# A scan stage whose C rows come by DMA, with three PSUM banks for B, the D term on TensorE and the output finished one chunk later

## The chip, the cores and the metric

The kernel runs on one core of one Trainium2 chip. The metric is the device time of one execution in microseconds. Before the change it is 2940.07 us, the median of three runs (2939.89 to 2944.61).

## The reference

Six sublayers follow one another on x (4 x 1024 tokens, width 256): a mixture of experts, attention, the mixture again, a second kind of mixture with gelu, a selective scan, and that second mixture again. Only the scan is changed. Cut to what matters, with n running over 16 states and d over 256 channels:

```python
x_dbl = einsum('bld,kd->blk', x, x_proj_w)            # 64 low-rank columns, 16 of B, 16 of C
delta, Bmat, Cmat = split(x_dbl, [64, 80])
delta = softplus(einsum('blr,dr->bld', delta, dt_proj_w) + dt_proj_b)
deltaA = exp(einsum('bld,dn->bldn', delta, -exp(A_log)))
deltaB_u = einsum('bld,bln->bldn', delta * x, Bmat)
h = deltaA_t * h + deltaB_u_t                          # over the 1024 tokens of a batch
y_t = einsum('bdn,bn->bd', h, Cmat_t)
y = y + x * D                                          # and this is added to the residual
```

## The kernel before

The six stages run one after the other, each a block with its own program for every engine, joined by semaphores; x stays in SBUF. The scan stage is `scan_mixer` (L1851 to L2328). It cuts the 4096 tokens into 8 chunks of 512. A batch is two chunks, so that an even chunk starts from zero and an odd one from the 32 last values of the chunk before (`state`). The channels are two halves, m = 0 and 1, of 128 partitions. With 16 states a chunk is 32 **slots**, s = 2n + m, and a **pair** is the two slots of a state n.

For each pair:

- PE spreads row n of B over 128 partitions, and row n of C likewise (`spread`, L2267 and L2269: a selection matrix `pick_bc` times `bcT`, three bfloat16 parts of B and C on 96 partitions). B goes to one of two banks `b_ps`, C to the one bank `c_ps`.
- ACT copies C to `c_bc` (L2176), then makes the decays `exp(delta * a)` of two slots (L2180).
- DVE multiplies `du` with B twice (`drives`, L2019; m = 0 into the bank `drive0`, m = 1 in place into B's bank) and runs the recurrence twice (`scans`, L2032). The order in `state_pair` is scan of m = 0, drive of m = 1, drive of the next pair's m = 0, scan of m = 1.
- POOL multiplies h with C (`hc`, L2115) and, in even chunks, keeps the last column (L2111).
- PE adds `hc` into `y_ps` with the identity (`collect`, L2276).

`h`, `decay` and `hc` are rings of four slots, so ACT can be up to four slots ahead of DVE. B's bank of state n is free when the second scan of n is over; `spread` of state n + 2 stands in PE's queue at slot 2n, behind the wait for just that scan (`s_h`), and the drive that needs it comes after the scan and a drive of the following pair.

Beside the pairs each chunk prepares the next: DVE takes the norm's statistics (after n = 1), POOL their power, ACT applies it (slot 10), PE turns it (`turn_half`, slots 7 and 8), ACT keeps the halves, PE makes the 64 low-rank rows (`project_low`, slot 12, two fp32 matmuls with 512 columns) and B and C (`project_bc`, slots 13 and 14). DVE splits B and C in three parts (`split_bc`, n = 8), PE makes the steps (`steps`, slot 17) and turns the parts (slot 21). ACT adds the bias and takes exp and log (slots 23 to 26; two table loads), DVE ends the softplus (`soft`, L2007, after n = 12 and 13), POOL makes `du` (slots 27 and 28). Two shared banks, `misc`, hold all of this in turn.

At a chunk's end DVE, which is one pair ahead, waits until all 32 `hc` are added, makes `y_out = x*D + y_ps` (`out`, L2048), PE turns it into the shared banks (`turn_out`, L2287), and DVE adds both halves to x (`add`, L2057). Chunks 0 to 5 are three turns of a hardware loop over two chunks; 6 and 7 are written out.

## Time and profile before

| what | value |
|---|---|
| median of three runs | 2940.07 us |
| the profiled execution | 2944.86 us |
| its span in the profile | 2943.1 us |
| the scan stage in it | about 1958 to 2559 us |
| granted TensorE clock, mean of the span | 0.937 |

The profiled execution took 1.76 us more than its span and lies 4.8 us above the median. All positions below are microseconds from the start of its span. PE is TensorE's matmul, PEld its weight load, DVE VectorE, ACT ScalarE, POOL GpSimd and SP SyncE, which here issues the transfers. A group's row gives the number of instructions, their busy time and the mean of one in ns, then the idle time of the engine just before them and what ended it. In a timeline `[1.07 <-DVE a_h L2032]` is idle time and its releaser. One fp32 matmul of this kernel is two matmul records.

### The profile page before, as it was taken

What the parts mean: (1) busy time and instruction counts of PE and PEld (TensorE: products, weight loads), DVE (VectorE), ACT (ScalarE), POOL (GpSimd) and SP (SyncE); (2) the same over time, 40 slices, a digit from 0 to 9 for tenths busy, and PEclk for the clock granted to TensorE, in tenths of its full rate; (3) what the DMA queues carried; (4) which work ended last, traced back from release to release, by engine and by line L of the source; (5) the groups of instructions that cost most, each with busy time, mean ns of one, the idle gap of its engine ahead of it and who ended that gap; (6) DMA issues with size and microseconds to landing.
All of it is one profiled execution on the core that took longest, in us unless ns stands there. A gap on an engine that the chain in (4) does not pass through costs nothing. (4 is left out here: it accounts for less than half of the span.)

```text
span 2943.1 us, 44702 instructions
## 1 busy us (share of the span) xinstructions
PE 2566.3 (87%) x12888; PEld 1660.0 (56%) x12888; DVE 2070.6 (70%) x4112; ACT 1460.4 (50%) x2742; POOL 771.5 (26%) x734
## 2 busy tenths in 40 slices
PE   6999988599999998699996999976777777599997
PEld 5888855244444443588885777752323233277775
DVE  4656668667777773366664688748888888867775
ACT  3233323166666667133332667645555555356664
POOL 1011000023333333101001122106666666611120
PEclk9999999599999999699998999988988888889999
DMA  4212126422222221211210111110000000011012
GB/s 157 65 51 63 62 72 198 95 67 75 68 70 70 69 73 35 95 62 47 68 59 18 58 58 58 38 31 1 1 0 0 0 0 1 1 58 58 29 58 86
DMA packets 128301, 160.07 MB, mean 54 GB/s; under 512 B 20673, under 2 KB 83073, under 8 KB 127825
## 3 DMA queue, kind: packets, MB, share of 16 engines
q1 hardware_dynamic: 128176, 158.60, 18.2%
q8 instruction: 55, 0.90, 0.1%
q14 instruction: 70, 0.57, 0.1%
HBM read 131.91 MB, written 26.25 MB: 54 GB/s over the span
## 5 line engine op out<-in xcount | busy, mean ns | idle before, releaser
L1676 DVE TENSOR_REDUCE a_max_of<-a_a 128x1 f32<-128x512 f32 (+3 forms) x608 | 382.9, 660 | 135.0 <-PE a_a L1756 80.0
L1604 ACT ACTIVATE a_probs<-a_b 128x512 f32<-128x512 f32 (+3 forms) x768 | 334.8, 498 | 145.8 <-PE a_b L1768 113.8
L2115 POOL TENSOR_TENSOR a_hc<-a_h,a_c_bc 128x512 f32<-128x512 f32 x256 | 324.7, 1272 | 103.0 <-DVE a_h L2032 93.5
L759 DVE SCALAR_TENSOR_TENSOR a_hid<-a_u,a_gelu_b,a_gate_bc 128x512 f32<-128x512 f32 x320 | 237.0, 744 | 123.2 <-ACT a_u L934 98.2
L374 ACT ACTIVATE a_silu<-a_x 128x512 f32<-128x512 f32 x160 | 95.6, 597 | 458.7 <-PE a_x L464 458.7
L2276 PE MATMUL a_y<-a_hc,w_ident 128*128 128x512 f32 x512 | 293.0, 678 | 12.5 <-POOL a_hc L2115 11.6
L233 DVE TENSOR_TENSOR a_prod<-a_silu,a_x 128x512 f32<-128x512 f32 x160 | 110.0, 688 | 234.2 <-PE a_x L470 232.9
L934 ACT ACTIVATE a_u<-a_u,w_f_b 128x512 f32<-128x512 f32 x336 | 220.4, 656 | 105.3 <-PE a_u L1034 103.8
L1752 PE MATMUL a_a<-a_k_stack,a_q_stack 96*128 96x512 bf16 (+3 forms) x768 | 236.0, 346 | 38.1 <-DVE a_k_stack L1723 23.2
L1768 PE MATMUL a_b<-a_q_stack,a_k_stack 99*128 99x512 bf16 (+3 forms) x768 | 199.4, 334 | 12.1 <-ACT a_probs L1604 7.0
L2176 ACT ACTIVATE a_c_bc<-a_c 128x512 f32<-128x512 f32 x128 | 76.3, 596 | 249.4 <-POOL a_hc L2115 173.7
L1558 POOL TENSOR_SCALAR_AFFINE_SELECT a_probs<-a_probs 128x512 f32<-128x512 f32 x128 | 81.6, 638 | 421.6 <-ACT a_probs L1604 421.6
L1034 PE MATMUL a_u<-a_gelu_h_hi,f_w_lo 128*128 128x512 f32 x336 | 182.7, 544 | 10.6 <-DVE a_hid L759 10.0
L483 PE MATMUL a_acc<-f_down_lo,a_hid_hi 128*128 128x256 f32 x640 | 181.1, 283 | 7.3 <-DVE a_hid_lo L244 6.8
L1752 PEld LDWEIGHTS a_a<-a_k_stack,a_q_stack 96*128 96x128 bf16 x768 | 73.1, 99 | 200.1 <-DVE a_max_of L1676 144.0
L483 PE MATMUL a_acc<-f_down_hi,a_hid_hi 128*128 128x256 f32 x640 | 179.7, 281 | 0.0
L483 PE MATMUL a_acc<-f_down_hi,a_hid_lo 128*128 128x256 f32 x640 | 179.2, 280 | 0.0
L767 DVE TENSOR_TENSOR a_hid_lo<-a_hid,a_hid_hi 128x512 fp32r<-128x512 f32 x224 | 177.4, 792 | 2.0 <-ACT a_hid_hi L930 1.4
L2276 PEld LDWEIGHTS a_y<-a_hc,w_ident 128*128 128x128 f32 x512 | 101.7, 215 | 125.8 <-POOL a_hc L2115 90.9
L2180 ACT ACTIVATE a_decay<-a_delta,a_a_neg 128x512 f32<-128x512 f32 x256 | 172.4, 712 | 0.1
L1778 PE MATMUL a_o<-a_probs,a_v_group 128*32 128x512 f32 (+3 forms) x1536 | 164.4, 500 | 1.3 <-POOL a_probs L1558 1.2
L930 ACT ACTIVATE a_hid_hi<-a_hid 128x512 fp32r<-128x512 f32 x224 | 140.3, 626 | 48.9 <-DVE a_hid L759 44.5
(246 smaller groups left out, 6125.8 us busy)
## 6 DMA issues: line engine op xcount, KB each, us to landing
a_gate_bc<-gate_rows SPq DMA_DIRECT2D x288, 256.0 KB, 4.4
qk_parts<-a1i_parts SPq DMA_DIRECT2D x96, 128.0 KB
v_rows<-a1i_v_pad SPq DMA_DIRECT2D x8, 1024.0 KB, 5.3
a_v_group<-v_rows SPq DMA_DIRECT2D x16, 512.0 KB, 4.4
a_inv_wide<-den_rows SPq DMA_DIRECT2D x64, 128.0 KB, 2.6
a_q_stack<-qk_parts SPq DMA_DIRECT2D x32, 192.0 KB, 3.0
a_k_stack<-qk_parts SPq DMA_DIRECT2D x96, 64.0 KB, 3.0
a_k_stack<-qk_parts SPq DMA_DIRECT2D x32, 192.0 KB, 3.2
```

What stands on the lines that cost most here:

```text
L483: last = pe.matmul(acc[:, t, :], hs[j][:, r, t * P:(t + 1) * P], w["down"][i][:, u, :], start=(u == 0 and t % 2 == 0 and i == 1), stop=(u ...
L759: dve.scalar_tensor_tensor(out=out, in0=act_out, scalar=gelu_b1[:, u:u + 1], in1=gate_bc[:, e, :], op0=ALU.subtract, op1=ALU.mult).then_in ...
L767: dve.tensor_tensor(hid_lo[:, r, :], hid[:, r, :], hid_hi[:, r, :].bitcast(F32), ALU.subtract).then_inc(s_lo, 1)
L934: act.activation(u_ps[:, u % 3, :], u_ps[:, u % 3, :], ACT.Gelu, bias=w["b1"][:, u:u + 1]).then_inc(s_gelu, 1)
L1034: last = pe.matmul(u_ps[:, u % 3, :], w[weight][:, u, :], h[:, par, :], start=start, stop=stop)
L1604: act.activation(probs[:, j % 2, h, lo:hi], b_ps[:, n % 3, lo % HALF:(hi - 1) % HALF + 1], ACT.Exp, scale=float(T) ** -0.5).then_inc(s_exp, 1)
L1676: dve.tensor_reduce(max_of[:, lo // HALF, heads[0]:heads[-1] + 1, i], a_ps[:, n % 2, 0:len(heads) * (hi - lo)].rearrange("p (h k) -> p h k ...
L1752: last = pe.matmul(a_ps[:, n % 2, at:at + hi - lo], qs[par][0:QK_ROWS, h, i * P:(i + 1) * P], ks[par][0:QK_ROWS, h, lo:hi], start=True, st ...
L1768: pe.matmul(b_ps[:, n % 3, at:at + hi - lo], ks[par][:, h, j * P:(j + 1) * P], qs[par][:, h, lo:hi], start=True, stop=True).then_inc(s_B, 1)
L2115: pool.tensor_tensor(hc[:, s % 4, :], h[:, s % 4, :], c_bc[:, (s // 2) % 2, :], ALU.mult).then_inc(s_hc, 1)
L2180: act.activation(decay[:, s % 4, :], delta[:, par, m, :], ACT.Exp, scale=a_neg[:, m, s // 2:s // 2 + 1]).then_inc(s_decay, 1)
L2276: pe.matmul(y_ps[:, m, :], const["ident"][:, :], hc[:, s % 4, :], start=(s < 2), stop=(s >= SLOTS - 2)).then_inc(s_y, 1)
```

## The change

Only `scan_mixer` and what feeds it change.

- **C.** Its 16 rows are computed with the low-rank product (`project_low` now gives 80 rows, in two steps at slots 18 and 19) and kept in `low[64:80]`. SP stores them to device memory (`c_rows`), waits for that, and spreads each row over 128 partitions into a ring of eight buffers `c_ring` (256 KB each, one per state). PE's C product, ACT's copy and `c_ps` are gone; POOL waits for the transfer.
- **B.** `b_ps` has three banks; `spread` of state n + 3 stands at slot 2n. The next chunk's first three stand at slots 28 to 30. `split_b` and the parts are half as wide.
- **D.** PE adds `diag(D)` times x to `y_ps` as the first matmul of each half of a chunk.
- **Output.** ACT copies `y_ps` to `y_out` (`keep_y`, at slot 4 of the next chunk), PE turns it at slots 4 and 5, DVE adds it after n = 4 and 5.
- The preparation moves a little later: `split_b` to n = 9, `soft` to n = 13 and 14, exp and log both to slot 29, the `du` to slots 28 and 30; the first drive of a chunk waits for one `du` instead of two. The four loops are written out.

```diff
         SLOTS = KD * STATES
...
+        RING = 8
+        LEAD = 3
...
-        c_bc = sb("c_bc", [P, 2, CH])
+        c_ring = sb("c_ring", [P, RING, CH])
...
-        b_ps = psum("b", [P, 2, CH])
+        b_ps = psum("b", [P, LEAD, CH])
         drive0 = psum("drive0", [P, CH])
-        c_ps = psum("c", [P, CH])
         y_ps = psum("y", [P, KD, CH])
...
+            for c in range(CHUNKS):
+                sp.wait_ge(s_act, used_act(c - 1 if c else None, LOW))
+                sp.dma_start(c_rows[c % 2], low[RANK:RANK + STATES, :]).then_inc(s_crow, 16)
+                sp.wait_ge(s_crow, 16 * (c + 1))
+                for n in range(STATES):
+                    i = c * STATES + n
+                    if i >= RING:
+                        sp.wait_ge(s_hc, 4 + 2 * (i - RING) + 2)
+                    sp.dma_start(c_ring[:, i % RING, :], c_rows[c % 2, n].partition_broadcast(P)).then_inc(s_c[i % RING], 16)
...
+                i = c * STATES + n
+                if n == 0:
+                    dve.wait_ge(s_du, 2 * c + m + 1)
                 if m == 0:
-                    if n == 0:
-                        dve.wait_ge(s_du, 2 * c + 2)
-                    dve.wait_ge(s_b, c * STATES + n + 1)
+                    dve.wait_ge(s_b, i + 1)
...
-            def out(c, par):
-
-                dve.wait_ge(s_y, c * SLOTS + SLOTS + 4)
-                for m in range(KD):
-                    last = dve.scalar_tensor_tensor(out=y_out[:, m, :], in0=xnT[:, par, m, :], scalar=w["D"][:, m:m + 1],
-                                                    in1=y_ps[:, m, :], op0=ALU.mult, op1=ALU.add)
-                last.then_inc(s_yout, 1)
-
...
+                    if c and n in (4, 5):
+                        add(c - 1, n - 4)
                     if not last:
                         if n == 1:
                             norm_stats(c + 1)
-                        if n == 8:
-                            split_bc(c, par)
-                        if n in (12, 13):
-                            soft(c + 1, 1 - par, n - 12)
+                        if n == 9:
+                            split_b(c)
+                        if n in (13, 14):
+                            soft(c + 1, 1 - par, n - 13)
                 if not last:
...
-            with dve.Fori(0, CHUNKS // 2 - 1) as pair:
-                c = pair * 2
-                chunk(c, 0)
-                chunk(c + 1, 1)
-            chunk(CHUNKS - 2, 0)
-            chunk(CHUNKS - 1, 1, last=True)
+            for c in range(CHUNKS):
+                chunk(c, c % 2, last=(c == CHUNKS - 1))
+            for r in range(2):
+                add(CHUNKS - 1, r)
...
+                    i = c * STATES + s // 2
                     if s % 2 == 0:
-                        pool.wait_ge(s_ck, c * STATES + s // 2 + 2)
+                        pool.wait_ge(s_c[i % RING], 16 * (i // RING + 1))
                     pool.wait_ge(s_y, n + 1)
-                    pool.tensor_tensor(hc[:, s % 4, :], h[:, s % 4, :], c_bc[:, (s // 2) % 2, :], ALU.mult).then_inc(s_hc, 1)
+                    pool.tensor_tensor(hc[:, s % 4, :], h[:, s % 4, :], c_ring[:, i % RING, :], ALU.mult).then_inc(s_hc, 1)
...
-                    if s in (27, 28) and not last:
-                        dus(c + 1, 1 - par, s - 27)
+                    if s in (28, 30) and not last:
+                        dus(c + 1, 1 - par, (s - 28) // 2)
...
                 if k == LOW:
-                    src = src[0:RANK, :]
...
+                    src = src[0:RANK + STATES, :]
+                    if chunk_of(beside):
+                        act.wait_ge(s_crow, 16 * chunk_of(beside))
...
+            def keep_y(c):
+                if c:
+                    act.wait_ge(s_fill, filled(c - 1, OUT1))
+                for m in range(KD):
+                    act.wait_ge(s_y, 4 + (c + 1) * SLOTS - 1 + m)
+                    act.activation(y_out[:, m, :], y_ps[:, m, :], ACT.Copy).then_inc(s_yout, 1)
...
-                if m == 0:
-                    i = c * STATES + s // 2
-                    act.wait_ge(s_c, i + 1)
-                    act.wait_ge(s_hc, 2 * i + 2)
-                    act.activation(c_bc[:, (s // 2) % 2, :], c_ps[:, :], ACT.Copy).then_inc(s_ck, 1)
                 act.wait_ge(s_h, n + 1)
                 if s < 2:
...
                     slot(c, par, s)
+                    if c and s == 4:
+                        keep_y(c - 1)
                     if not last:
                         if s == 10:
                             norm_apply(c + 1)
-                        if s in (15, 16):
-                            keep(c, par, TA + s - 15, xnT[:, 1 - par, s - 15, :])
-                        if s == 19:
-                            keep(c, par, LOW, low[:, :])
-                        if s in (23, 24):
-                            biased(c, par, s - 23)
+                        if s in (16, 17):
+                            keep(c, TA + s - 16, xnT[:, 1 - par, s - 16, :])
                         if s == 25:
+                            keep(c, LOW, low[:, :])
+                        if s in (27, 28):
+                            biased(c, s - 27)
+                        if s == 29:
                             exps(c)
-                        if s == 26:
                             logs(c)
-                        if s == 27:
-                            keep(c, par, BCT, bcT[:, 1 - par, :])
+                        if s == 31:
+                            keep(c, BT_, bT[:, 1 - par, :])
...
+            def steps(beside, m):
+                if m == 0:
+                    pe.wait_ge(s_act, used_act(beside, LOW))
+                    pe.wait_ge(s_dve, used_b(beside))
+                pe.matmul(bank(beside, DT0 + m)[:, :], w["dt_w"][:, m * P:(m + 1) * P], low[0:RANK, :], start=True, stop=True).then_inc(s_fill, 1)
+
...
+            def spread(c, n):
                 i = c * STATES + n
                 if n == 0:
                     pe.wait_ge(s_act, 6 * (c + 1))
-                pe.wait_ge(s_h, 2 * i + 2)
-                pe.matmul(b_ps[:, n % 2, :], pick_bc[:, n, :], bcT[:, par, :], start=True, stop=True).then_inc(s_b, 1)
-                pe.wait_ge(s_ck, i + 1)
-                pe.matmul(c_ps[:, :], pick_bc[:, STATES + n, :], bcT[:, par, :], start=True, stop=True).then_inc(s_c, 1)
+                if i >= LEAD:
+                    pe.wait_ge(s_h, 4 + 2 * (i - LEAD) + 2)
+                pe.matmul(b_ps[:, i % LEAD, :], pick_b[:, n, :], bT[:, c % 2, :], start=True, stop=True).then_inc(s_b, 1)
 
             def collect(c, par, s):
                 n, m = c * SLOTS + s, s % 2
-                if s == 0:
-                    pe.wait_ge(s_yout, c + 1)
+                if s < 2:
+                    if c == 0 and s == 0:
+                        pe.wait_ge(s_diag, 1)
+                    if c:
+                        pe.wait_ge(s_yout, 2 * (c - 1) + m + 1)
+                    pe.matmul(y_ps[:, m, :], diag_D[:, m, :], xnT[:, par, m, :], start=True, stop=False)
                 pe.wait_ge(s_hc, n + 5)
-                pe.matmul(y_ps[:, m, :], const["ident"][:, :], hc[:, s % 4, :], start=(s < 2), stop=(s >= SLOTS - 2)).then_inc(s_y, 1)
...
+                pe.matmul(y_ps[:, m, :], const["ident"][:, :], hc[:, s % 4, :], start=False, stop=(s >= SLOTS - 2)).then_inc(s_y, 1)
...
+            def turn_out(c, r):
+                if r == 0:
+                    pe.wait_ge(s_yout, 2 * c + 2)
+                    pe.wait_ge(s_act, 6 * min(c + 2, CHUNKS))
...
-                    if s % 2 == 0:
-                        n = s // 2 + 2
-                        if n < STATES:
-                            spread(c, par, n)
-                        elif not last:
-                            spread(c + 1, 1 - par, n - STATES)
+                    if s % 2 == 0 and s // 2 + LEAD < STATES:
+                        spread(c, s // 2 + LEAD)
+                    if not last and s in (28, 29, 30):
+                        spread(c + 1, s - 28)
                     collect(c, par, s)
+                    if c and s in (4, 5):
+                        turn_out(c - 1, s - 4)
                     if not last:
-                        if s in (7, 8):
-                            turn_half(c, par, s - 7)
-                        if s == 12:
-                            project_low(c, par, 1 - par)
-                        if s in (13, 14):
-                            project_bc(par, 1 - par, (2 * (s - 13), 2 * (s - 13) + 1))
-                        if s == 17:
-                            steps(c, par)
-                        if s == 21:
-                            turn_bc(c, par)
-                turn_out(c, par, last)
+                        if s in (8, 9):
+                            turn_half(c, s - 8)
+                        if s in (14, 15, 16, 17):
+                            project_b(c, 1 - par, s - 14)
+                        if s in (18, 19):
+                            project_low(c, 1 - par, s - 18)
+                        if s in (22, 23):
+                            steps(c, s - 22)
+                        if s == 25:
+                            turn_b(c)
...
-    g["sc_low"] = rows(a["L1_attn_x_proj_w"][0:RANK].T)
-    g["sc_bc"] = rows(a["L1_attn_x_proj_w"][RANK:].T)
+    to_low, to_b, to_c = np.split(a["L1_attn_x_proj_w"], [RANK, RANK + STATES])
+    g["sc_low_c"] = rows(np.concatenate([to_low, to_c], 0).T)
+    g["sc_b"] = rows(to_b.T)
```

PE beside the projections, chunk 6 before (`a_b`, `a_c`: the spreads; `a_y`: `collect`):

```order
L2267 MATMUL a_b<-a_bcT,a_pick_bc 128x512
L2269 MATMUL a_c<-a_bcT,a_pick_bc 128x512
L2276 MATMUL a_y<-a_hc,w_ident 128x512
L2237 MATMUL a_misc<-a_xnT,w_sc_low 64x512 x2
L2276 MATMUL a_y<-a_hc,w_ident 128x512
L2243 MATMUL a_misc<-w_sc_bc,a_xnT 128x32 x4
L2267 MATMUL a_b<-a_bcT,a_pick_bc 128x512
```

and now:

```order
L2267 MATMUL a_b<-a_bT,a_pick_b 128x512
L2278 MATMUL a_y<-a_hc,w_ident 128x512
L2237 MATMUL a_misc<-w_sc_b,a_xnT 128x16 x2
L2278 MATMUL a_y<-a_hc,w_ident 128x512
L2237 MATMUL a_misc<-w_sc_b,a_xnT 128x16 x2
L2267 MATMUL a_b<-a_bT,a_pick_b 128x512
L2278 MATMUL a_y<-a_hc,w_ident 128x512
L2243 MATMUL a_misc<-a_xnT,w_sc_low_c 80x512
L2278 MATMUL a_y<-a_hc,w_ident 128x512
L2243 MATMUL a_misc<-a_xnT,w_sc_low_c 80x512
L2267 MATMUL a_b<-a_bT,a_pick_b 128x512
L2278 MATMUL a_y<-a_hc,w_ident 128x512 x2
```

The C product left, and the two low-rank matmuls (L2243) stand in two slots instead of one behind the other.

PE at the end of chunk 6 before:

```order
L2269 MATMUL a_c<-a_bcT,a_pick_bc 128x512
L2276 MATMUL a_y<-a_hc,w_ident 128x512 x2
L2287 MATMUL a_misc<-w_ident,a_y_out 128x128 x8
L2267 MATMUL a_b<-a_bcT,a_pick_bc 128x512
L2269 MATMUL a_c<-a_bcT,a_pick_bc 128x512
L2276 MATMUL a_y<-a_hc,w_ident 128x512 x2
```

and now, from the end of a chunk into the next:

```order
L2267 MATMUL a_b<-a_bT,a_pick_b 128x512
L2278 MATMUL a_y<-a_hc,w_ident 128x512
L2267 MATMUL a_b<-a_bT,a_pick_b 128x512
L2278 MATMUL a_y<-a_hc,w_ident 128x512 x2
L2267 MATMUL a_b<-a_bT,a_pick_b 128x512
L2276 MATMUL a_y<-a_xnT,a_diag_D 128x512
L2278 MATMUL a_y<-a_hc,w_ident 128x512
L2276 MATMUL a_y<-a_xnT,a_diag_D 128x512
L2278 MATMUL a_y<-a_hc,w_ident 128x512
L2267 MATMUL a_b<-a_bT,a_pick_b 128x512
L2278 MATMUL a_y<-a_hc,w_ident 128x512 x2
```

The eight transposes of `a_y_out` stood between the chunks; now the D products (L2276) do, and the transposes come at slots 4 and 5 of the next chunk.

ACT beside the softplus, chunk 6 before:

```order
L2145 ACTIVATE a_z<-a_misc,w_sc_dt_b 128x512
L2146 ACTIVATE a_z_abs<-a_misc,w_sc_dt_b 128x512
L2180 ACTIVATE a_decay<-a_delta,a_a_neg 128x512
L2162 ACTIVATE a_z_exp<-a_z_abs 128x512 x2
L2176 ACTIVATE a_c_bc<-a_c 128x512
L2180 ACTIVATE a_decay<-a_delta,a_a_neg 128x512
L2168 ACT_TABLE_LOAD
L2168 ACTIVATE a_z_log<-a_z_exp,w_one 128x512 x2
L2180 ACT_TABLE_LOAD
L2180 ACTIVATE a_decay<-a_delta,a_a_neg 128x512
L2157 ACTIVATE a_bcT<-a_misc 96x512
```

and now:

```order
L2182 ACTIVATE a_decay<-a_delta,a_a_neg 128x512
L2143 ACTIVATE a_z<-a_misc,w_sc_dt_b 128x512
L2144 ACTIVATE a_z_abs<-a_misc,w_sc_dt_b 128x512
L2182 ACTIVATE a_decay<-a_delta,a_a_neg 128x512
L2169 ACTIVATE a_z_exp<-a_z_abs 128x512 x2
L2175 ACT_TABLE_LOAD
L2175 ACTIVATE a_z_log<-a_z_exp,w_one 128x512 x2
L2182 ACT_TABLE_LOAD
L2182 ACTIVATE a_decay<-a_delta,a_a_neg 128x512 x2
L2157 ACTIVATE a_bT<-a_misc 48x512
```

The copies of C (L2176) left, and exp and log follow each other directly.

## Rows read from the trace of the kernel before

**Rows 1.** Windows before the first state product, from there to the end, and the last chunk.
```profile
core 0: us, PE busy (x) PEld busy (x) DVE busy (x) ACT busy (x) POOL busy (x), PEclk, DMA share, GB/s
1958.10:1987.35 29.25, 13.36 (x40) 5.96 (x40) 4.76 (x19) 15.18 (x24) 4.10 (x4) 0.63 0.11 27
1987.35:2559.40 572.05, 411.26 (x1080) 165.05 (x1080) 507.11 (x663) 310.18 (x509) 367.13 (x412) 0.90 0.00 0
...
2484.00:2553.40 69.40, 48.61 (x115) 17.05 (x116) 67.07 (x77) 32.08 (x54) 48.46 (x43) 0.95 0.00 1
```

**Rows 2.** Waits of DVE, 1987.35 to 2560: waiting line, releaser; total, times, longest.
```profile
DVE a_drive L2019 <- PE a_b L2267: 26.5, 15, 4.9
DVE a_delta L2007 <- ACT a_z_log L2168: 12.5, 7, 2.0
DVE x L2057 <- PE a_misc L2287: 9.4, 12, 1.5
DVE a_h L2032 <- ACT a_decay L2180: 5.0, 2, 2.5
DVE a_h L2032 <- issue: 4.0, 7, 0.9
DVE a_drive L2019 <- POOL a_du L2103: 2.9, 4, 2.4
```

**Rows 3.** Groups of DVE, 1987.35 to 2553.4: a scan and `out`.
```profile
L2032 DVE TENSOR_TENSOR_SCAN a_h<-a_decay,a_state,a_b 128x512 f32<-128x512 f32 x64 | 81.6, 1275 | 0.0
...
L2048 DVE SCALAR_TENSOR_TENSOR a_y_out<-a_xnT,w_sc_D,a_y 128x512 f32<-128x512 f32 x14 | 9.7, 732 | 0.0
```

**Rows 4.** Timeline of PE in the last chunk, 2536 to 2545.
```profile
2539.75 0.39 PE L2267 MATMUL a_b<-a_bcT,a_pick_bc 96*128 96x512 bf16 x1 [1.07 <-DVE a_h L2032]
...
2540.19 2.03 PE L2276 MATMUL a_y<-a_hc,w_ident 128*128 128x512 f32 x4
2543.28 0.39 PE L2267 MATMUL a_b<-a_bcT,a_pick_bc 96*128 96x512 bf16 x1 [1.07 <-DVE a_h L2032]
```

**Rows 5.** Timeline around a late B product, PE 2163 to 2169 and DVE 2100 to 2200.
```profile
2164.11 3.30 PE L2237 MATMUL a_misc<-a_xnT,w_sc_low 128*64 128x512 f32 x4 [1.75 <-ACT a_xnT L2157]
...
2169.62 0.70 DVE L2019 TENSOR_TENSOR a_drive<-a_du,a_b 128x512 f32<-128x512 f32 x1 [3.66 <-PE a_b L2267]
```

**Rows 6.** Timeline of ACT, 2182 to 2192: the softplus of the next chunk.
```profile
2184.57 0.73 ACT L2180 ACTIVATE a_decay<-a_delta,a_a_neg 128x512 f32<-128x512 f32 x1
2185.18 1.15 ACT L2162 ACTIVATE a_z_exp<-a_z_abs 128x512 f32<-128x512 f32 x2
...
2187.44 1.28 ACT L2168 ACT_TABLE_LOAD   x1
2188.74 1.33 ACT L2168 ACTIVATE a_z_log<-a_z_exp,w_one 128x512 f32<-128x512 f32 x2
```

**Rows 7.** Timeline of PE and POOL before the first state, 1966 to 1988.
```profile
1969.15 3.50 PE L2237 MATMUL a_misc<-a_xnT,w_sc_low 128*64 128x512 f32 x4 [0.69 <-ACT a_xnT L2157]
...
1984.44 2.88 POOL L2103 TENSOR_TENSOR a_du<-a_delta,a_xnT 128x512 f32<-128x512 f32 x2 [20.10 <-DVE a_delta L2007]
```

**Rows 8.** The chain in the next stage, 2590 to 2600: rows stored, then spread.
```profile
2595.07 1.46 DMA gate_rows<-a_gT
...
2596.55 3.25 DMA a_gate_bc<-gate_rows
```

**Rows 9.** The page: GB/s in 40 slices of the span.
```profile
GB/s 157 65 51 63 62 72 198 95 67 75 68 70 70 69 73 35 95 62 47 68 59 18 58 58 58 38 31 1 1 0 0 0 0 1 1 58 58 29 58 86
```

**Rows 10.** Groups of POOL: the C product on the page, and one in attention.
```profile
L2115 POOL TENSOR_TENSOR a_hc<-a_h,a_c_bc 128x512 f32<-128x512 f32 x256 | 324.7, 1272 | 103.0 <-DVE a_h L2032 93.5
...
L1571 POOL TENSOR_TENSOR a_out_n<-a_out_sum,a_inv_wide 128x512 f32<-128x512 f32 x32 | 40.0, 1269 | 9.8 <-DMA a_inv_wide<-den_rows 9.7
```

**Rows 11.** Timeline of PE at the lower clock, 2137 to 2147.
```profile
2140.73 0.61 PE L2267 MATMUL a_b<-a_bcT,a_pick_bc 96*128 96x512 bf16 x1 [3.45 <-DVE a_h L2032]
...
2141.56 3.62 PE L2276 MATMUL a_y<-a_hc,w_ident 128*128 128x512 f32 x4
```

More of the change, by code:

```diff
@@ L1913, in scan_mixer @@
         chain = sem("part_steps")
-        s_bcp = sem("bc_parts_ready")
+        s_bp = sem("b_parts_ready")
         s_z = sem("z_ready")
@@ L2124, in _ @@
                 dus(0, 0, m)
-            with pool.Fori(0, CHUNKS // 2 - 1) as pair:
-                c = pair * 2
-                chunk(c, 0)
-                chunk(c + 1, 1)
-            chunk(CHUNKS - 2, 0)
-            chunk(CHUNKS - 1, 1, last=True)
+            for c in range(CHUNKS):
+                chunk(c, c % 2, last=(c == CHUNKS - 1))
         @block.scalar
@@ L2213, in _, with turn_half @@
             act.wait_ge(once, 2)
-            with act.Fori(0, CHUNKS // 2 - 1) as pair:
-                c = pair * 2
-                chunk(c, 0)
-                chunk(c + 1, 1)
-            chunk(CHUNKS - 2, 0)
-            chunk(CHUNKS - 1, 1, last=True)
+            for c in range(CHUNKS):
+                chunk(c, c % 2, last=(c == CHUNKS - 1))
+            keep_y(CHUNKS - 1)
         @block.tensor
         def _(pe):
-            def turn_half(beside, at, k):
+            def turn_half(beside, k):
                 if k == 0:
@@ L2326, in _ @@
-            chunk(CHUNKS - 2, 0)
-            chunk(CHUNKS - 1, 1, last=True)
+                turn_half(None, k)
+            for t in range(CT):
+                project_b(None, 0, t)
+            for k in range(KD):
+                project_low(None, 0, k)
+            for m in range(KD):
+                steps(None, m)
+            turn_b(None)
+            pe.wait_ge(s_pick, 16)
+            for n in range(LEAD):
+                spread(0, n)
+            for c in range(CHUNKS):
+                chunk(c, c % 2, last=(c == CHUNKS - 1))
@@ L2331, in build @@
+            for r in range(2):
+                turn_out(CHUNKS - 1, r)
 def build(nc, ins, out, stages):
```

207 lines of the change are left out of this document (91 added, 116 removed).

## The prediction

> **What bounds the kernel now.** I took the windows of the scan stage first, since only it changes. From the first state product at 1987.35 to the end of the stage at 2559.40 it lasts 572.05 us, and DVE is busy for 507.11 of them [rows 1]: it is the bound, at 89%, and 64.9 us are its idle time. The other engines have room (PE 411, POOL 367, ACT 310). Next I read what ended that idle time [rows 2]; the six rows shown make 60.3 us of it. The largest is a drive that waits 26.5 us, in 15 pieces, for PE's product of B. The last chunk shows what is left when nothing is prepared beside the pairs: DVE 67.07 of 69.40 us. There a pair takes 3.53 us (2539.75 to 2543.28), PE needs 2.5 us of it, C included, and then waits 1.07 us for DVE's scan [rows 4]. So a microsecond of DVE work or wait taken away in this stage is worth a microsecond, as long as no other engine comes later than its rings allow, and work taken from PE, ACT and POOL is worth only the waits that it ends.
>
> **The change, part by part.** Gains are negative.
>
> *B's third bank.* Before, the product of state n + 2 can start when the second scan of n ends, and DVE wants it after one more scan and one drive, 1.2 and 0.6 us from start to start (1275 ns [rows 3] and 0.70 us [rows 5] long, less a tenth that overlaps), so 1.8 us later. Whatever stands in PE's queue just then makes it late: the two low-rank matmuls took 3.30 us in one piece, and the drive behind them waited 3.66. With three banks the product of n + 3 starts at the same event and is wanted one pair later, 1.8 + 3.5 = 5.3 us. C's product, which stood between B and the collects, is gone, and the low-rank matmuls stand in two slots. Nothing of 3.3 us makes it late any more. Of 26.5 us I leave 2: **-24.5** (bounds: -26.5, and -13 if PE lags in half of the places).
>
> *D and the output.* DVE's `out` leaves: 9.7 us for the 14 instructions of seven chunks [rows 3], straight work of the bound: **-9.7**, a firm term. The wait of `add` for the transposes, 9.4 us [rows 2], loses its cause in seven chunks, as the transposes stand at slots 4 and 5 and `add` comes after n = 4 and 5, with four scans in between: **-8.7**; the last chunk keeps its 0.7. What is added: two D products per chunk, each as long as a collect, about 1 us (four collects' records took 2.03 us for two [rows 4]), on PE, and two copies on ACT, which lost sixteen. Both have room, but both carry a wait. PE's D product waits for `keep_y`, behind it stand all collects. `keep_y` is in ACT's queue behind the decay of slot 4, which is free after the new chunk's first scan; the last old collect comes about 2.5 us after the last old scan, so the second copy ends some 3.3 us after it. PE's next B product, which stands ahead of the D product, itself waits for the new chunk's second scan, 3.6 us after the same event. The new wait therefore hides behind one that is there anyway. If that cover is gone, PE is late by the difference, and B still has 5.3 us.
>
> *The loop and the edges of a chunk.* The decays were late twice (5.0 us), both where PE and ACT had fallen behind at a chunk's end; issue after the loop's branch and register work costs 4.0, the `du` 2.9 [rows 2]. ACT's copy of C waited for POOL and PE and held up the decays; it is gone, the loop is gone, and the first drive needs one `du` now. Of 11.9 us I take **-11** (bounds -11.9 and -5).
>
> *The softplus.* This one I expect to get worse. Count from T, the end of pair 12. At slot 22 PE stands behind the wait for the second scan of pair 11, T - 3.5. B takes 0.2 to 0.4, the collect 1.0, the first step 0.9 at the upper clock: the first half is there at T - 1.3. ACT then does two bias passes, a decay, two bias passes, a decay, all of the size of the decay that took 0.73, so about 0.65 each from start to start: T + 2.6; both exps 1.15, the table 1.28, the first log 0.7 [rows 6]: T + 5.7. DVE wants it one pair after T, at T + 3.5. That is a wait of 2.2 us in each of seven chunks, 15.4 against 12.5 now [rows 2]: **+2.9** (bounds: -9, if PE's step is there when ACT comes; +12, if it is at the lower clock each time). In the same way the B rows are projected until the end of slot 17, 3.3 us after the scan of slot 17, and `split_b` wants them 3.5 us after it. That is tight: **+2** (bounds 0 and +10). `split_b` itself has half the elements; I count nothing.
>
> *Before the first state and at the end.* The chain to the low-rank rows keeps its length: B is projected ahead of them and not behind. But the first drive waits for one `du` of the two in 2.88 us [rows 7]: -1.4; at the end the first copy needs not wait for the last collect: -0.6. Together **-2**.
>
> *C by DMA.* In the next stage the same two steps, rows stored and then spread from device memory, take 1.46 and 3.25 us in the chain [rows 8]. `low` is kept at ACT's slot 25, which is about T - 6; the first C row lands at T - 1, and POOL wants it for the next chunk's slot 0, beyond T + 13. From then on each row is asked for eight pairs ahead, 28 us. Sixteen rows of 256 KB in some 63 us are 67 GB/s (0.256 x 16 / 63), what the attention slices and the next stage carry [rows 9]. POOL's product of the same size takes 1269 ns in attention, with that traffic, and 1272 here without [rows 10], so the traffic does not slow the engine with the least room. **0**.
>
> **The sum.** -24.5 - 9.7 - 8.7 - 11 + 2.9 + 2 - 2 = -51.0 us. Against the profiled execution's own 2944.86 us that is 2893.9. That execution lies 4.8 us above the median of 2940.07, so for the median I forecast 2940.07 - 51.0 = **2889.1 us**, 1.7% less. About 0.2%, 6 us, is what a measurement of this kernel can tell from no change.
>
> **What the clock may do.** PE's granted clock is 0.90 on the mean over the scan [rows 1]: for about a fifth of the time it is at 1.2 GHz and else at 2.4. Low stretches follow PE's idle times, as the 3.45 us before the spread at 2140.73 [rows 11]. The last chunk, where PE is busy 48.61 of 69.40 us without a long pause, has 0.95. The change takes C's work from a PE that waits, which makes it idler, and takes away the long pauses at a chunk's ends. I take it as even. The Trainium skill, "TensorE: Matmul & The Clock Gate", section "A second HAM failure mode: psum-queue depth-cycling", speaks against the change: a PE that goes round through PSUM banks and idles briefly between groups loses throughput, since its clock swings between the levels. The trace agrees in so far as the clock is not full in this stage; by that rule the time would come out near the second case below.
>
> **The rivals.**
>
> *PE's lag comes back (2 in 10).* PE falls to the lower clock in the pauses, and a pair then needs 0.61 + 3.62 = 4.2 us [rows 11] of DVE's 3.5, so that its preparations come late: in each of seven chunks one wait as the 3.66 of rows 5 stays or appears at the softplus or the split. That gives back 7 x 3.66 = 26: 2889 + 26 = 2915. For it: the clock above; two places with a margin under a microsecond. Against it: rings and banks with 5.3 us.
>
> *The new order does not do what it says (3 in 100).* `keep_y` in ACT's and the D product in PE's queue close a ring between chunks: PE's collects wait for ACT, ACT's decays for the last collects, and the waits for B and decays return. Then only the firm -9.7, the 4.0 of issue and -2 stay: about 2924.
>
> *Slower: PE becomes the bound at the lower clock (5 in 100).* If it stayed there, the pairs of a chunk would take 16 x 4.23 = 67.7 us, the low-rank product 3.50 [rows 7], the steps, of the same size, another 3.5, the D products 3.6: at least 78.3 us of PE against 71.5 us per chunk now (572.05 / 8). 8 x 6.8 = 54 us more: 2994 or above. It decides once PE's work in a chunk passes 71.5 us, that is when it runs nearly all of it at the lower clock. Against it: a PE that is always busy was not left at the lower clock in any chunk here.
>
> *More than 65 us are saved (1 in 20):* all waits go, the softplus wait too: 26.5 + 9.7 + 9.4 + 11.9 + 9 + 2 = 68.5, 2872.
>
> **How the numbers follow.** My forecast, a gain of 38 to 65 us, has 0.65, the larger gain 0.05, the lag 0.20, the ring 0.03, slower 0.05, and about 0.02 is left for a gain that just disappears. The range 2872 to 2915 goes from the largest gain to the lag's price so that the slower case, the ring's and the vanished gain are outside it, a tenth in all, and some of the lag's case above its price. Faster by over 0.2%: 0.93; within 0.2%: 0.02; slower: 0.05.
>
> **What would show it.** Right: the scan stage near 550 us from 1958 and not 601; DVE's wait for B under 5 us; no wait of `add` except in the last chunk; no wait of `hc` for a transfer; a softplus wait of about 2 us in each chunk. Wrong: a wait of `hc` for `c_ring`; waits of the first pairs for B or decays behind `keep_y`; a granted clock well under 0.90 in the stage; state products longer than now, which would mean that the transfers disturb DVE after all.

## The result, and the profile after

| | before | after |
|---|---|---|
| median | 2940.76 us (4 runs, 2939.89 to 2944.61) | 2900.24 us (4 runs, 2894.59 to 2908.95) |
| profiled execution | 2944.86 us | 2908.95 us |
| its span | 2943.1 us | 2907.1 us |
| scan stage in it | 1958.12 to 2559.39, 601.3 us | 1968.45 to 2523.45, 555.0 us |
| first drive to the end of the stage | 572.05 us | 526.55 us |

The ratio is 0.9858, 95% interval 0.984 to 0.9876: about 42 us, 36 to 47, faster. 2889.1 was forecast, from 2872 to 2915. The scan stage lost 46.3 us. In this execution it also began 10.3 us later, although nothing ahead of it was changed. A second set of runs of the same kernel (after_again below) has it begin at 1960.99, and over the twelve experiments its start lies between 1953.58 and 1962.24: that is chance, so the length of the stage is the better measure. It is the length in one execution each time.

The windows of the changed kernel, before the first drive and from there to the end (busy time and count of each engine, then granted clock, DMA share, GB/s); they answer to rows 1:

```profile
core 0: us, PE busy (x) PEld busy (x) DVE busy (x) ACT busy (x) POOL busy (x), PEclk, DMA share, GB/s
1968.45:1996.90 28.45, 12.88 (x39) 7.02 (x39) 4.86 (x21) 13.49 (x21) 2.84 (x4) 0.59 0.26 79
1996.90:2523.45 526.55, 418.67 (x985) 154.22 (x985) 491.14 (x647) 266.94 (x398) 368.48 (x414) 0.88 0.19 61
```

DVE is busy 491.14 us and idle 35.4, before 507.11 and 64.9 [rows 1]: 16.0 us less work, 29.5 less waiting. It is still the bound, now at 93%. What ended its idle time from 1996 on (total, times, longest), the answer to rows 2. The second block is the softplus's row:

```profile
DVE x L2058 <- PE a_misc L2288: 3.9, 1, 3.9
DVE a_b_parts L2001 <- PE a_misc L2237: 3.0, 4, 1.1
DVE a_h L2043 <- DVE a_b_parts L2009: 1.9, 7, 0.3
...
DVE a_drive L2030 <- POOL a_du L2104: 1.2, 1, 1.2
DVE a_h L2043 <- issue: 0.2, 1, 0.2
```
```profile
DVE a_delta L2017 <- ACT a_z_log L2175: 24.0, 7, 6.9
```

The wait for B is not there at all, nor any for a decay. The largest left is the softplus, 24.0 us in seven chunks against 12.5. Six of the seven waits are 2.7 to 3.0 us and one is 6.9. Here is one of the six, first PE, then ACT, then DVE:

```profile
2175.61 0.39 PE L2267 MATMUL a_b<-a_bT,a_pick_b 48*128 48x512 bf16 x1 [1.78 <-DVE a_h L2043]
...
2179.02 0.39 PE L2267 MATMUL a_b<-a_bT,a_pick_b 48*128 48x512 bf16 x1 [0.80 <-DVE a_h L2043]
2179.34 1.12 PE L2278 MATMUL a_y<-a_hc,w_ident 128*128 128x512 f32 x2
2180.39 1.12 PE L2251 MATMUL a_misc<-a_low,w_sc_dt_w 64*128 64x512 f32 x2
```
```profile
2181.55 0.69 ACT L2143 ACTIVATE a_z<-a_misc,w_sc_dt_b 128x512 f32<-128x512 f32 x1 [1.83 <-PE a_misc L2251]
...
2182.71 0.72 ACT L2182 ACTIVATE a_decay<-a_delta,a_a_neg 128x512 f32<-128x512 f32 x1
2183.66 0.69 ACT L2143 ACTIVATE a_z<-a_misc,w_sc_dt_b 128x512 f32<-128x512 f32 x1 [0.23 <-PE a_misc L2251]
...
2185.43 1.14 ACT L2169 ACTIVATE a_z_exp<-a_z_abs 128x512 f32<-128x512 f32 x2
2186.59 1.28 ACT L2175 ACT_TABLE_LOAD   x1
2187.89 1.33 ACT L2175 ACTIVATE a_z_log<-a_z_exp,w_one 128x512 f32<-128x512 f32 x2
```
```profile
2181.17 1.21 DVE L2043 TENSOR_TENSOR_SCAN a_h<-a_decay,a_b 128x512 f32<-128x512 f32 x1
...
2188.71 0.69 DVE L2017 SCALAR_TENSOR_TENSOR a_delta<-a_z,a_z_log 128x512 f32<-128x512 f32 x1 [2.91 <-ACT a_z_log L2175]
```

Read it from the scan at 2181.17: its end, 2182.4, is T, the end of pair 12. B, the collect and the first step put the bias pass at T - 0.8. From there ACT needs 7.1 us, so DVE can go on at T + 6.3. The wait of 6.9 us is in chunk 0, where PE is at the lower clock:

```profile
2039.92 0.39 PE L2267 MATMUL a_b<-a_bT,a_pick_b 48*128 48x512 bf16 x1 [1.78 <-DVE a_h L2043]
...
2043.34 0.61 PE L2267 MATMUL a_b<-a_bT,a_pick_b 48*128 48x512 bf16 x1 [0.20 <-DVE a_h L2043]
...
2045.88 2.07 PE L2251 MATMUL a_misc<-a_low,w_sc_dt_w 64*128 64x512 f32 x2
...
2049.88 2.07 PE L2251 MATMUL a_misc<-a_low,w_sc_dt_w 64*128 64x512 f32 x2
```

One step takes 2.07 us instead of 1.12, and the collects between them likewise. The pause of 1.78 us ahead of it is the same as at 2175.61, where PE stayed at the upper clock: a pause of that length does not decide it alone.

The next rows are C's transfers, from the page, and PE's waits in the stage:

```profile
a_c_ring<-c_rows SPq DMA_DIRECT2D x128, 256.0 KB, 3.2
```
```profile
PE a_b L2267 <- DVE a_h L2043: 59.2, 47, 8.4
PE a_b L2267 <- ACT a_bT L2157: 26.0, 7, 3.9
PE a_misc L2230 <- DVE x L2058: 18.1, 6, 3.4
```

A C row lands 3.2 us after its issue; POOL's product does not wait for it once. PE, on the other hand, now waits for DVE's `add` before `turn_half` (18.1 us) and for ACT's copy of B's parts before a chunk's first spread (26.0). What the first of these pauses does is seen in the experiment out_at_end.

### The profile page after: what moved, and what is told of

It reads as the page before. It is cut to its first block and busy times, and to the rows that moved or that the text cites. A ratio compares the mean times of both kernels' runs of the same rounds, so it can differ in the third digit from the quotient of the medians.

```text
span 2907.1 us, 42998 instructions
## 1 busy us (share of the span) xinstructions
PE 2585.4 (89%) x12792; PEld 1660.6 (57%) x12792; DVE 2054.0 (71%) x4098; ACT 1415.8 (49%) x2628; POOL 771.5 (27%) x734
## 5 line engine op out<-in xcount | busy, mean ns | idle before, releaser
L2117 POOL TENSOR_TENSOR a_hc<-a_h,a_c_ring 128x512 f32<-128x512 f32 x256 | 324.7, 1275 | 83.6 <-DVE a_h L2043 72.0
L2278 PE MATMUL a_y<-a_hc,w_ident 128*128 128x512 f32 x512 | 308.9, 704 | 6.5 <-POOL a_hc L2117 5.8
L2182 ACT ACTIVATE a_decay<-a_delta,a_a_neg 128x512 f32<-128x512 f32 x256 | 182.7, 720 | 220.8 <-DVE a_h L2043 213.6
L1034 PE MATMUL a_u<-a_gelu_h_hi,f_w_lo 128*128 128x512 f32 x336 | 182.8, 544 | 11.5 <-DVE a_hid L759 11.0
L875 POOL TENSOR_TENSOR a_rstd<-a_var_eps,w_minus_half 128x4 f32<-128x4 f32 x16 | 16.2, 1016 | 526.5 <-DVE a_var_eps L687 526.3
L2278 PEld LDWEIGHTS a_y<-a_hc,w_ident 128*128 128x128 f32 x512 | 90.9, 210 | 111.6 <-issue 61.5
```

Of the source, the lines that this page charges most:

```text
L1034: last = pe.matmul(u_ps[:, u % 3, :], w[weight][:, u, :], h[:, par, :], start=start, stop=stop)
L2117: pool.tensor_tensor(hc[:, s % 4, :], h[:, s % 4, :], c_ring[:, i % RING, :], ALU.mult).then_inc(s_hc, 1)
L2182: act.activation(decay[:, s % 4, :], delta[:, par, m, :], ACT.Exp, scale=a_neg[:, m, s // 2:s // 2 + 1]).then_inc(s_decay, 1)
L2278: pe.matmul(y_ps[:, m, :], const["ident"][:, :], hc[:, s % 4, :], start=False, stop=(s >= SLOTS - 2)).then_inc(s_y, 1)
```

## The experiments

All times are medians. The runs of the kernel before beside them have medians of 2940.3 to 2942.0. "Stage" is the length of the scan stage in the profile, and "clock" the mean granted clock in it. Waits for the softplus are without the 10 us ahead of the first state. "Slower" and "faster" below are against after_again, where nothing else is said.

| run | time | ratio to before | stage | clock in it | waits of DVE |
|---|---|---|---|---|---|
| after_again | 2898.34 | 0.9851 | 557.7 | 0.86 | softplus 25.7, split 5.7 |
| lead2 | 2921.65 | 0.9936 | 581.9 | 0.85 | B 29.6, softplus 20.4 |
| no_traffic | 2899.27 | 0.9857 | 553.7 | 0.87 | softplus 22.0, split 5.5 |
| before_flat | 2937.34 | 0.9979 | 597.0 | 0.88 | B 30.4, softplus 12.9 |
| out_at_end | 2910.20 | 0.9890 | 573.1 | 0.89 | softplus 25.2, x 6.2 |
| shift | 2903.69 | 0.9871 | 565.9 | 0.84 | softplus 13.2, decay 15.9 |
| warm | 2932.31 | 0.9967 | 587.8 | 0.91 | split 35.1, softplus 25.1 |
| warm1 | 2917.51 | 0.9921 | 578.5 | 0.88 | split 26.9, softplus 21.4 |
| shift_warm | 2905.83 | 0.9878 | 562.4 | 0.96 | decay 13.2, softplus 10.7 |
| ring8 | 2897.96 | 0.9853 | 557.9 | 0.86 | softplus 25.7, split 5.8 |
| ring8_shift | 2898.32 | 0.9854 | 558.7 | 0.84 | softplus 21.6, decay 3.3 |
| ring8_shift_warm | 2880.49 | 0.9799 | 539.9 | 0.94 | softplus 6.6 |

**after_again**, no edit: the changed kernel measured again.

> The changed kernel once more, unchanged, as the base of the other runs. Its scan stage was 555.0 us in the first profile (601.3 before), 46.3 us less, while the medians differ by 40.5. If the missing 6 us are chance of that one execution (its stages ahead of the scan began it 10.3 us later), the scan stage again takes 553 to 557 us and the start of the scan lies anywhere between 1958 and 1969. If the changed program itself slows the unchanged stages, the scan again begins near 1968 and the time stays 40 us below before.

The stage took 557.7 us, just past the bound set, and began at 1960.99. The late start of the first profile was chance. 43 to 46 us of the stage answer to a median difference of 40 to 43.

**lead2**

```diff
-        LEAD = 3
+        LEAD = 2
...
-                    if not last and s in (28, 29, 30):
-                        spread(c + 1, s - 28)
+                    if not last and s in (28, 30):
+                        spread(c + 1, (s - 28) // 2)
```

> Two PSUM banks for B instead of three, the next chunk's first two products at slots 28 and 30. Theory that the third bank ended the 26.5 us of DVE's wait for B: the wait comes back where PE is held at slot 8 behind DVE's add, some 1.8 us in each of six chunks, and where the clock is low, so 10 to 20 us slower than the changed kernel, with a wait of a_drive for PE a_b in the profile. Rival, that it was C's product leaving PE and the split low-rank step: at most 3 us slower and no such wait.

DVE's waits in its scan stage:

```profile
DVE a_drive L2030 <- PE a_b L2267: 29.6, 15, 4.0
DVE a_b_parts L2001 <- PE a_misc L2237: 9.4, 1, 9.4
```

The whole wait came back, 29.6 us in 15 pieces, as many as before [rows 2], and the time rose by 23 us, more than the 10 to 20 expected. So the third bank ended this wait, and C's product leaving PE did not end it by itself. (The 9.4 us of the split are ahead of the first state; in the chunks its 3.0 to 5.7 us are gone here, and the softplus wait is 4 to 5 shorter.)

**no_traffic**

```diff
-            for c in range(CHUNKS):
+            for c in range(1):
...
-                for n in range(STATES):
+                for n in range(RING):
...
-                        pool.wait_ge(s_c[i % RING], 16 * (i // RING + 1))
+                        pool.wait_ge(s_c[i % RING], 16)
```

> The ring of C is filled once, with the first eight rows of chunk 0, and nothing is stored or spread afterwards; POOL multiplies with the old rows, so the C of all later states is wrong, everything else is done. Theory that the 33 MB of transfers cost nothing: within 2 us of the changed kernel, product and scan durations the same. Rival, that the transfers slow ACT, DVE or POOL at SBUF: 5 us or more faster, with shorter instructions.

ACT's wait for the store of the rows was cut to match. 2899.27 against 2898.34: the transfers cost nothing that can be measured. The stage is 1 to 4 us shorter, most of it in the softplus wait, where chunk 0 waits 3.3 us and not 7. The durations are the same: a drive 675 to 687 ns here and 676 to 686 in after_again.

**before_flat**: in the kernel before, each `Fori` over two chunks became a Python loop over six.

> The kernel before with the scan's four hardware loops written out, nothing else. Theory that the loop costs DVE 4.0 us of issue in seven places and partly the late decays after a branch: the scan stage 3 to 8 us shorter than 601.3, and no issue wait. Rival, that the longer program is fetched late and slows other stages or the scan: no faster, or slower.

The ratio is 0.9979, interval 0.9968 to 0.9989: some 6 us faster than the kernel before, and 4.2 us in the stage. But the waits named issue, which the theory had go, stayed:

```profile
DVE x L2057 <- PE a_misc L2281: 6.9, 10, 1.2
DVE a_h L2032 <- issue: 4.5, 7, 0.9
```

They are no cost of the loop. What left were the two late decays, 5.0 us, and 2.5 us of `add`'s wait; the wait for B grew from 26.5 to 30.4. What the issue waits are was not settled; they lie at the first scan of a chunk, and 0.2 us of them is left in the changed kernel.

**out_at_end**

```diff
+            def out(c, par):
+                dve.wait_ge(s_y, c * SLOTS + SLOTS + 4)
+                for m in range(KD):
+                    last = dve.scalar_tensor_tensor(out=y_out[:, m, :], in0=xnT[:, par, m, :], scalar=w["D"][:, m:m + 1],
+                                                    in1=y_ps[:, m, :], op0=ALU.mult, op1=ALU.add)
+                last.then_inc(s_yout, 1)
...
                     state_pair(c + 1, 1 - par, 0)
+                out(c, par)
+                for r in range(2):
+                    add(c, r)
...
-                    pe.matmul(y_ps[:, m, :], diag_D[:, m, :], xnT[:, par, m, :], start=True, stop=False)
```

> The changed kernel with D and the output as before: DVE's two multiply-adds with D, the transposes and both adds between the chunks, no D product on PE and no keep_y on ACT. Theory that these steps on DVE and their waits cost 9.7 + 8.7 us: 18 to 25 us slower than the changed kernel, with a wait of x for PE a_misc in seven chunks. Rival, that the work moved to PE and ACT came back as other waits there, so that undoing it costs less than 10 us.

The stage grew by 15 to 18 us. The time grew by 12, less than the 18 to 25 expected and more than the rival's 10. DVE's waits there:

```profile
DVE a_b_parts L2001 <- PE a_misc L2240: 9.4, 1, 9.4
DVE x L2065 <- PE a_misc L2287: 6.2, 9, 0.8
```

Its work is 14 to 16 us more (510.43 busy in the stage against 494.4 to 496.0), 11.2 of them `out`, and the wait of `add` is 6.2 us where it had been 9.4 before the change. Both parts of the theory are there, the second smaller than expected. The split wait of the chunks, 3.0 to 5.7, went away in return (the 9.4 left are ahead of the first state), and PE has no wait at `turn_half` here. So the new order pays back a few us as that wait. The mean clock is 0.89 here, but the softplus wait is as long as in after_again: that the pause at `turn_half` costs anything through the clock is not shown.

**shift**: every slot number of the preparation on PE and ACT two less, the output's transposes at 3 and 4, and

```diff
-                    if c and n in (4, 5):
-                        add(c - 1, n - 4)
+                    if c and n == 3:
+                        add(c - 1, 0)
+                        add(c - 1, 1)
...
-                        if s in (22, 23):
-                            steps(c, s - 22)
+                        if s in (20, 21):
+                            steps(c, s - 20)
```

> The whole preparation of the next chunk two slots earlier on PE and ACT (norm at 8, turn at 6 and 7, B at 12 to 15, low-rank at 16 and 17, steps at 20 and 21, bias at 25 and 26, exp and log at 27), the output's transposes at slots 3 and 4 and both adds after n = 3; DVE's split and softplus stay after n = 9, 13 and 14. Theory that the softplus wait (24.0 us in seven chunks) is the length of the chain steps, bias, exp, table, log counted from PE's slot: it starts a pair, 3.5 us, earlier, the waits of 2.9 go and that of 6.9 becomes 3.4, the split wait of 3.0 goes too: 20 to 24 us faster than the changed kernel. Rival, that ACT or PE is held by something else in that place (the decays' ring, the banks): the wait stays above 15 us and the time within 5.

My theory fell as it stood: 20 to 24 us less were expected, and the time is 5 us longer. The rival named 15 us of softplus wait or more; it is 13.2. A stretch of PE, and DVE's new wait:

```profile
2095.82 0.39 PE L2268 MATMUL a_b<-a_bT,a_pick_b 48*128 48x512 bf16 x1 [3.14 <-DVE a_h L2043]
...
2097.19 1.97 PE L2252 MATMUL a_misc<-a_low,w_sc_dt_w 64*128 64x512 f32 x2
...
2101.09 2.07 PE L2252 MATMUL a_misc<-a_low,w_sc_dt_w 64*128 64x512 f32 x2
```
```profile
DVE a_h L2043 <- ACT a_decay L2183: 15.9, 12, 1.8
```

PE waits 3.14 us, and after one spread and one collect it is at the lower clock. Pair 12 ends at 2102.83 here (T). The first step ends at T - 3.7 and not at T - 0.9, so it is 2.8 us earlier, but the second, at T + 0.3 and not T + 1.2, only 0.9 of the intended 3.5, and both exps stand behind it. The softplus wait fell from 24.0 to 13.2. Behind the two table loads, however, the decays are now late for DVE, 15.9 us.

**shift_warm**, **warm** and **warm1**: one matmul with zero weights behind each of the first 30 collects of a chunk (two in warm and shift_warm), on the shift or on the changed kernel:

```diff
                 pe.matmul(y_ps[:, m, :], const["ident"][:, :], hc[:, s % 4, :], start=False, stop=(s >= SLOTS - 2)).then_inc(s_y, 1)
+                if s < 30:
+                    for _ in range(2):
+                        pe.matmul(y_ps[:, m, :], nil[:, :], bT[:, c % 2, :], start=False, stop=False)
```

> The changed kernel with two more bf16 matmuls behind each of the first 30 collects of a chunk, with zero weights into y_ps, which leave the sum as it is. Theory that the low clock is what makes the softplus wait 6.9 instead of 2.9 in one chunk and the split late: granted clock in the scan above 0.95 instead of 0.86, the softplus wait still near 2.9 in each chunk (its chain is ACT's), 4 to 8 us faster than the changed kernel. Rival, that PE's queue length matters and not its clock: the 0.43 us of extra work per slot delay the steps, 5 to 20 us slower.

> The kernel with the preparation two slots earlier and the same zero matmuls. The plain shift had its steps at the lower clock (1.97 us for one instead of 1.12) after PE had waited 3.14 us, and waits of 13.2 for the softplus and 15.9 for decays. Theory that the lower clock alone took the shift's gain: with PE kept busy the clock is above 0.95, both waits fall under 5 us together, and it is 15 to 25 us faster than the changed kernel. Rival, that ACT's own work around the two table loads fills its ring of four decays: the decay wait stays above 8 us whatever the clock.

> The changed kernel with one zero matmul behind each of the first 30 collects, the preparation in its place and four decay buffers. If the zero matmuls gain by the clock alone, this is some 10 us or more faster than the changed kernel (2898 to 2900). If they gain only where the preparation also starts early enough, it is within 5 us of it or slower: the steps at slot 22 stay where they are, the softplus wait stays near 2.9 per chunk, and the split, which had 0.2 us of margin, waits longer.

On the changed kernel the rival was right both times: 34 us slower with two (warm) and 19 with one (warm1). The split, which the prediction had put at a margin of 0.2 us, waits in every chunk; in warm1:

```profile
DVE a_b_parts L2002 <- PE a_misc L2239: 26.9, 7, 5.4
DVE a_delta L2018 <- ACT a_z_log L2177: 21.4, 7, 3.2
```

On the shift two of them raised the clock to 0.96, but the decay wait stayed at 13.2, and the time is 7 us longer where 15 to 25 less were expected. That is what the rival said, which put the decay wait down to ACT's ring of four.

**ring8** and **ring8_shift**: eight decay buffers; in the second on the shift, with exp and log at slot 29.

```diff
-        decay = sb("decay", [P, 4, CH])
+        decay = sb("decay", [P, 8, CH])
...
-                act.wait_ge(s_h, n + 1)
+                act.wait_ge(s_h, max(n - 3, 1))
```

> The changed kernel with eight decay buffers instead of four, all else in its place. Theory that the softplus wait is the chain from PE's steps at slots 22 and 23 through ACT: more decays ahead do not start it earlier, so waits near 2.9 per chunk stay (20 to 26 us over seven chunks) and the scan stage is 553 to 560 us, as the changed kernel's. Rival, that ACT comes late to the chain because it may be only four slots ahead: the wait falls below 12 us.

> Preparation two slots earlier, eight decay buffers, exp and log at slot 29 behind two more decays. In the shift with four buffers the decays behind the two table loads waited 13 to 16 us whatever the clock. Theory that this is the length of the ring (exp, table, log, table and a decay take 5.7 us beside 7 us of cover): with eight buffers the decay wait is under 2 us, the softplus wait at most 12 us without the prologue, the scan stage 540 to 550 us, 8 to 18 us less than the changed kernel's. Rival, that what the shift lost lies in the lower clock at the steps: the softplus wait stays above 12 and the stage within 5 us of 556.

ring8 is the changed kernel to the microsecond (2897.96): ACT's lead over DVE does not set the softplus wait. ring8_shift cut the decay wait from 15.9 to 3.3 us (under 2 expected). Which of its two steps did that, the longer ring or exp and log behind two more decays, was not tried apart. It kept 21.6 of softplus wait and the stage at 558.7, so for that part the rival held. Its steps:

```profile
L2252 PE MATMUL a_misc<-a_low,w_sc_dt_w x32: 589/1057/1219, 1972.4 to 2433.9; 64*128 64x512 f32 x32
```

**ring8_shift_warm**, the same with one zero matmul.

> The same with one zero matmul behind each of the first 30 collects. Theory that the softplus wait that is left in ring8_shift comes from steps at the lower clock: granted clock 0.9 or more in the scan, softplus wait below 8 us without the prologue, 3 to 10 us faster than ring8_shift. Rival, as in warm: the added work makes PE late for the split or the steps, and it is slower than ring8_shift.

```profile
L2254 PE MATMUL a_misc<-a_low,w_sc_dt_w x32: 587/589/693, 1981.4 to 2423.8; 64*128 64x512 f32 x32
```
```profile
DVE a_delta L2018 <- ACT a_z_log L2178: 6.6, 7, 1.8
DVE x L2059 <- PE a_misc L2294: 3.9, 1, 3.9
```
```profile
1962.24:2502.14 539.90, 486.86 (x1264) 161.33 (x1264) 501.44 (x668) 269.25 (x418) 371.25 (x416) 0.94 0.21 64
```

Minimum, median and maximum of a step's record are 589, 1057 and 1219 ns without the zero matmul and 587, 589 and 693 with it. The softplus wait is 6.6 us, the clock 0.94, the stage 539.9. The time is 2880.49 us, ratio 0.9799 (0.9785 to 0.9812): 18 us under ring8_shift, where 3 to 10 were expected, as much under the changed kernel, and the fastest tried. Of the stage's 18.8 us against ring8_shift, 15.0 are softplus wait and 3.3 the last of the decay wait.

## Why the prediction was right, and where its terms were off

| step of the sum | forecast | measured in the stage |
|---|---|---|
| B's third bank | -24.5 | -26.5 (wait gone); undone: +29.6 |
| `out` off DVE | -9.7 | -9.7 |
| wait of `add` | -8.7 | -8.7; only the last chunk still waits |
| decay, issue, `du` | -11 | -9.3 (9.5 to 0.2) |
| softplus | +2.9 | +11.5 (12.5 to 24.0; 25.7 in after_again) |
| split | +2 | +3.0 (5.7 in after_again) |
| before the first state, end | -2 | -0.8 and -0.8 (29.25 to 28.45; 1.4 of `out` gone, waits 3.3 to 3.9) |
| C by transfer | 0 | 0 (no_traffic) |
| not counted: split half as wide | 0 | -3.0 busy |
| not counted: softplus itself slower | 0 | +2.0 busy |
| not counted: drives and scans | 0 | -2.2 busy (491.3 to 489.1) |

The measured column sums to -44.5 of the stage's -46.3; the rest is spread over small groups. The last row is chance: in after_again the same groups are busy 491.6 us. The total of 51 was too large by 5 in the stage, and part of that nearness is luck, as the split's smaller work, not counted, made up for 3.0. The median missed by 11 us. The other 6 lie between the one profiled execution of each kernel and the medians: with after_again's stage, 43.5 us shorter, the medians (42.7 apart) agree. The mechanisms named for the large terms were right. The step that failed by size is **the softplus**. Its chain was placed correctly, and ACT's part of it was right to a tenth (3.9 us from the first bias pass to the exps). Two things were under-sized. PE's three instructions ahead of it took 0.3, 1.1 and 1.1 us from start to start and not 0.3, 1.0 and 0.9, and the first began at T - 3.4 and not T - 3.5, so the bias pass came at T - 0.8 and not T - 1.3. With the logs, a bit later too, that is 0.65 us more in each of seven chunks (2.85 on the mean of six, against 2.2), 4.6. And one chunk, chunk 0, met PE at the lower clock and waited 6.9: another 4.0 (it waits 7.0 in after_again and out_at_end too). Together these are the whole 8.6 by which the term was off. The lower clock stood in the prediction only as a bound, with every chunk at it.

I also counted something twice: the `du` row's 2.9 us hold 2.4 ahead of the first drive, which the term for the first state used once more (-1.4; it fell from 2.4 to 1.2). So only 9.5 of the 11.9 us lay where -11 was taken from them, and 9.3 of these went. The cause given for 4.0 of them, the loop, was wrong: in before_flat they stayed. The 67 GB/s of C's rows are 65 by the prediction's own factors (0.256 x 16 / 63), and the stage ran at 61 to 62.

**The cover named for the D product** held: no D product waits for `keep_y` in PE's list. What I did not name is `turn_half`, which stands behind DVE's adds now and makes PE idle for 18.1 us. In out_at_end, where it does not wait, the split wait is gone too.

**The rivals.** "PE's lag comes back" was seen in full in one chunk of seven; its mechanism, a pause, then the lower clock, then late preparation, is real, as the rows of shift show, and ring8_shift against ring8_shift_warm. The mean clock in the stage fell from 0.89 to 0.86. "The new order does not do what it says" is out by the waits. PE did not become the bound: 431.55 us busy of 555.0. By the rule of the Trainium skill, "TensorE: Matmul & The Clock Gate", section "A second HAM failure mode: psum-queue depth-cycling", brief idle times between groups take throughput by swings of the clock. The traces agree more than I had allowed: steps at 1057 ns median (ring8_shift) fell to 589 when zero matmuls filled the pauses. The case that the prediction tied to that rule is its first rival, the lag at 2915; the time came out 15 us below.

## What to carry to other kernels

When a wait of the bound engine is for another engine's product, ask which instruction stands ahead of that product and how long after its release it is wanted; one more buffer that moves the wanted time by a whole period can end such waits, while taking other work off the late engine may not (lead2). Here a chain with a fixed place in several queues (step, bias, exp, table, log) gained only when every engine in it started earlier and kept its pace: the shift, the ring and the zero matmuls were each worth nothing or less alone, and 18 us together. Idle time on TensorE was not free where its next short task was waited for.

## What the runs showed of the hardware that I had not expected

Extra work on TensorE made a kernel faster: on ring8_shift, 30 zero matmuls per chunk raised the granted clock in the scan from 0.84 to 0.94 and brought the median record of a step from 1057 to 589 ns. The same 30 on the changed kernel made it 19 us slower (warm1).

DVE's softplus and the small cast of the split grew longer when they met POOL's products, while the drives with an operand in PSUM did not. Group rows, changed kernel:

```profile
L2030 DVE TENSOR_TENSOR a_b<-a_du,a_b 128x512 f32<-128x512 f32 x128 | 85.9, 671 | 0.0
...
L2017 DVE SCALAR_TENSOR_TENSOR a_delta<-a_z,a_z_log 128x512 f32<-128x512 f32 x14 | 11.5, 822 | 24.0 <-ACT a_z_log L2175 24.0
...
L2005 DVE CAST a_b_parts<-a_b_rest 128x64 bf16<-128x64 f32 x7 | 4.7, 665 | 0.2
```

The cast of 128x64 took 0.20 us before the first state, with POOL idle, and 665 ns on the mean here; the softplus 680 ns before, 822 now, and 1030 in ring8_shift_warm. Both read SBUF alone. The single instructions show what happens. One cast beside a product of POOL, and one with none running:

```profile
2169.97 1.27 POOL L2117 TENSOR_TENSOR a_hc<-a_h,a_c_ring 128x512 f32<-128x512 f32 x1
...
2170.16 1.13 DVE L2005 CAST a_b_parts<-a_b_rest 128x64 bf16<-128x64 f32 x1
...
2369.30 0.19 DVE L2005 CAST a_b_parts<-a_b_rest 128x64 bf16<-128x64 f32 x1
```

The product ends at 2171.24 and the cast at 2171.29. Of the seven casts in the chunks, five began while a product ran, took 0.45 to 1.13 us, and each ended 0.05 to 0.06 us after it; the other two took 0.19 and 0.20. In the same way each chunk's first softplus met no product and took 0.69 us, and the second began during POOL's `du`, took 0.83 to 1.04 and ended some 0.55 us after it. In the kernel before, each chunk's second softplus began ahead of POOL's instruction and took 0.67; beside the one at 2119.29, POOL's product, begun at 2119.46, took 1.63 us instead of 1.27. So in these rows whichever started second was held by the other, on DVE as on POOL.

The Trainium skill, "SBUF — State Buffer", section "SBUF: two separate sides", says that DVE and GpSimd share one pair of ports, held for a whole instruction, and that a DVE instruction with two SBUF inputs can be blocked by a GpSimd one that reads SBUF. The softplus rows agree, in both orders. That it is this lock was not tried by itself.
